# Attention heads stacked in the two row halves of TensorE, maxima read from PSUM two banks at a time

**Profiler page.** The page is one execution under the profiler, slowest core; times in us unless marked ns, Lnnn a source line. Parts: engine busy times, 40 slices in busy tenths (PEclk is TensorE's granted clock), DMA queues, the critical chain, the costliest instruction groups (busy, mean ns, idle before and its releaser), DMA issues. The chain is left out here.

```text
span 3529.3 us, 60870 instructions
## 1 busy us (share of the span) xinstructions
PE 3294.7 (93%) x19008; PEld 2223.8 (63%) x19008; DVE 2595.7 (74%) x5407; ACT 1502.1 (43%) x1911; POOL 507.1 (14%) x485
## 2 busy tenths in 40 slices
PE   6868999999999999999999999869999999999999
PEld 5644554554555555555555555458888888888888
DVE  7866776776777767777777777277777777777776
ACT  2312555555555555555555565622322222222221
POOL 5660100000010100000001000142111111111110
PEclk9976999999999999999999999989999999999999
DMA  5895322313322331331232231120000010010100
GB/s 188 290 242 78 52 45 49 61 30 56 55 42 43 54 66 33 55 55 35 51 55 44 47 50 40 36 72 25 25 31 26 28 40 25 25 31 25 38 12 13
DMA packets 190208, 200.26 MB, mean 57 GB/s; under 512 B 27952, under 2 KB 127664, under 8 KB 189872
## 3 DMA queue, kind: packets, MB, share of 16 engines
q1 hardware_dynamic: 189872, 196.06, 25.2%
HBM read 126.76 MB, written 69.21 MB: 56 GB/s over the span
## 5 line engine op out<-in xcount | busy, mean ns | idle before, releaser
L729 DVE TENSOR_REDUCE at_part<-at_psm 128x1 f32<-128x512 f32 (+2 forms) x1936 | 1242.5, 682 | 416.9 <-PE at_psm L784 295.3
L673 ACT ACTIVATE at_probs<-at_pss 128x1024 f32<-128x1024 f32 (+3 forms) x1280 | 1100.8, 896 | 915.5 <-PE at_pss L766 912.4
L784 PE MATMUL at_psm<-at_k,at_q 126*128 126x512 f32 (+3 forms) x2560 | 956.5, 421 | 35.2 <-DMA at_k<-k_lo 25.9
L766 PE MATMUL at_pss<-at_q,at_k 128*128 128x512 f32 (+3 forms) x2560 | 768.4, 386 | 74.4 <-DMA at_q<-m_all 50.9
L784 PEld LDWEIGHTS at_psm<-at_k,at_q 126*128 126x128 f32 x2560 | 486.2, 197 | 538.4 <-DVE at_part L729 385.6
L804 PE MATMUL at_pso<-at_probs,at_v 128*32 128x512 f32 (+3 forms) x5120 | 608.0, 547 | 0.1
L766 PEld LDWEIGHTS at_pss<-at_q,at_k 128*128 128x128 f32 x2560 | 459.7, 195 | 177.7 <-issue 67.8
L1031 ACT ACTIVATE fe_silu<-fe_psg 128x512 f32<-128x512 f32 x256 | 153.1, 598 | 896.2 <-PE fe_psu L1254 895.9
L664 POOL TENSOR_SCALAR_AFFINE_SELECT at_probs<-at_probs 128x512 f32<-128x512 f32 x256 | 163.2, 637 | 1857.7 <-ACT at_probs L673 1857.7
L1254 PE MATMUL fe_psg<-fe_x2s,fe_w_ex 128*128 128x512 f32 x1536 | 406.3, 399 | 20.9 <-DVE fe_h_f L1141 11.5
L1254 PE MATMUL fe_psu<-fe_x2s,fe_w_ex 128*128 128x512 f32 x1536 | 402.3, 396 | 0.0
(11 more groups left out here) (118 smaller groups left out, 1782.0 us busy)
## 6 DMA issues: line engine op xcount, KB each, us to landing
v_all<-pr_v SPq DMA_DIRECT2D x64, 256.0 KB, 4.2
at_q<-q_hi SPq DMA_DIRECT2D x128, 128.0 KB, 3.8
at_q<-q_lo SPq DMA_DIRECT2D x128, 128.0 KB, 4.9
at_k<-k_hi SPq DMA_DIRECT2D x128, 128.0 KB, 5.8
at_k<-k_lo SPq DMA_DIRECT2D x128, 128.0 KB, 6.2
at_v<-v_all SPq DMA_DIRECT2D x64, 256.0 KB, 3.9
pr_x<-in_L_attn_x_dram SPq DMA_DIRECT2D x16, 512.0 KB, 4.3
q_hi<-pr_qk_h SPq DMA_DIRECT2D x16, 512.0 KB, 2.8
```

The lines of the kernel that those rows point to most:

```text
L673: act.activation(probs[u % RING][:, 2 * half:2 * half + 2, first:], ps_s[half][:, :, first:], ACT.Exp, scale=HD ** -0.5).then_inc(exp_read ...
L729: dve.tensor_reduce(part[:, j, h:h + len(segments), i, c], ps_m[y % BANKS][:, first:first + len(segments) * width].rearrange("p (a n) -> p ...
L766: ins = pe.matmul(ps_s[half][:, h % 2, first:], k_st[k][:, h, kb * P:(kb + 1) * P], q_st[k][:, h, j * TILE + first:(j + 1) * TILE], start= ...
L784: ins = pe.matmul(ps_m[y % BANKS][:, first:first + width], q_st[k][0:KMAX, h, query:query + P], k_st[k][0:KMAX, h, c * TILE:c * TILE + wid ...
```

**Old kernel.**

| what | before |
|---|---|
| median of the timed runs | 3528.35 us |
| the profiled execution's span | 3529.3 us |
| TensorE (PE) busy, whole span | 3294.7 us (93%) |
| VectorE (DVE) busy | 2595.7 us (74%) |
| ScalarE (ACT) busy | 1502.1 us (43%) |
| PE busy from 1000 to 1600 us, inside attention | 570.93 of 600 us, granted clock 0.97 |
| DVE and ACT busy in the same stretch | 448.21 us and 336.71 us |

**Reference program.**

```python
q, k, v = (heads(layernorm(x) @ w + b) for w, b in ((wq, bq), (wk, bk), (wv, bv)))
scores = einsum("bhqd,bhkd->bhqk", q, k) / sqrt(16)
attn = softmax(where(causal, scores, lowest), axis=-1)
x = x + einsum("bhqk,bhkd->bhqd", attn, v) @ wo + bo
x = x + experts(layernorm(x))
```

**Patch.** Each head's stack loses one of its four slots and the filling rows: three slots of 16 rows and two rows for the maxima, 50 in all, with even heads on rows 0 to 49 and odd heads on rows 64 to 113. The buffers of queries and keys hold two heads per column range instead of one. The maxima are written into four banks, and VectorE reads two banks with one instruction; the order of the items is changed so that two successive cells are alike and, beside the diagonal, belong to opposite halves. A rows item now takes two banks, one of them empty. The scores use three banks in turn, one per head, and ScalarE takes one exponential per head instead of one per two heads.

```diff
+HALF = P // 2
+PAIRS_G = G // 2
+KMAX = 3 * HD
+KSCORE = KMAX + 2
+Q_STACK, K_STACK = (0, 0, 1), (0, 1, 0)
-KMAX = P - 2
-KSCORE = P
...
-BANKS = 3
-KMAX = P - 2
-KSCORE = P
-def max_items():
-    items = []
+BANKS = 4
+SBANKS = 3
+def max_cells():
+    cells = []
     for j in reversed(range(TILES_B)):
-        for h in range(0, G, 2):
-            for head in (h, h + 1):
-                items.append(("chunk", j, j, [(head, 3, 0, 4 * P)]))
-                items.append(("chunk", j, j, [(head, 2, 0, 3 * P), (head, 0, 3 * P, P)]))
-            pair = [(h, 1, 0, 2 * P), (h + 1, 1, 2 * P, 2 * P)]
-            items += [("chunk", j, j, [x]) for x in pair] if (j, h) == (0, 0) else [("chunk", j, j, pair)]
+        cells += [("chunk", j, j, [(h, 3, 0, 4 * P)]) for h in range(G)]
+        cells += [("chunk", j, j, [(h, 2, 0, 3 * P), (h, 0, 3 * P, P)]) for h in range(G)]
+        for h in range(2):
+            cells.append(("chunk", j, j, [(h, 1, 0, 2 * P), (h + 2, 1, 2 * P, 2 * P)]))
         for c in reversed(range(j)):
-            items += [("chunk", j, c, [(h, i, 0, TILE)]) for i in range(BLOCKS) for h in range(G)]
+            cells += [("chunk", j, c, [(h, i, 0, TILE)]) for i in range(BLOCKS) for h in range(G)]
     for j in range(TILES_B):
-        last = max(y for y, x in enumerate(items) if x[0] == "chunk" and x[1] == j)
-        items.insert(min(last + 1 + LATER, len(items)), ("rows", j))
-    return items
...
+def max_ops():
+    ops, y = [], 0
+    while y < NI:
+        if CELLS[y][0] == "chunk":
+            assert CELLS[y][:3] == CELLS[y + 1][:3] and widths(y) == widths(y + 1)
+        ops.append((y, y + 1))
+        y += 2
+    return ops
...
-        q_st = [sb(f"q{k}", [KSCORE, G, S], F32R) for k in range(2)]
-        k_st = [sb(f"k{k}", [KSCORE, G, S], F32R) for k in range(2)]
+        q_st = [sb(f"q{k}", [P, PAIRS_G, S], F32R) for k in range(2)]
+        k_st = [sb(f"k{k}", [P, PAIRS_G, S], F32R) for k in range(2)]
...
-        ps_s = [ctx.enter_context(nc.psum_tensor(f"at_pss{m}", [P, 2, TILE], F32)) for m in range(2)]
-        ps_m = [ctx.enter_context(nc.psum_tensor(f"at_psm{m}", [P, TILE], F32)) for m in range(BANKS)]
+        ps_s = ctx.enter_context(nc.psum_tensor("at_pss", [P, SBANKS, TILE], F32))
+        ps_m = ctx.enter_context(nc.psum_tensor("at_psm", [P, BANKS, TILE], F32))
...
-            for stack, halves in ((q_st[k], (q_hi, q_hi, q_lo, q_lo)), (k_st[k], (k_hi, k_lo, k_hi, k_lo))):
-                for slot, dram in enumerate(halves):
-                    sp.dma_start(stack[slot * HD:(slot + 1) * HD, :, cols].bitcast(F32),
-                                 dram[rows, cols].rearrange("(h r) n -> r h n", r=HD)).then_inc(landed[k][c], 16)
+            for stack, parts, slots in ((q_st[k], (q_hi, q_lo), Q_STACK), (k_st[k], (k_hi, k_lo), K_STACK)):
+                for a in range(2):
+                    for slot, part_n in enumerate(slots):
+                        first = a * HALF + slot * HD
+                        sp.dma_start(stack[first:first + HD, :, cols].bitcast(F32),
+                                     parts[part_n][rows, cols].rearrange("(p a r) n -> a r p n", a=2, r=HD)[a]).then_inc(landed[k][c], 16)
...
-                for half in range(2):
-                    act.wait_ge(score_psum, n * (2 * NU) + 2 * u + half + 1)
-                    act.activation(probs[u % RING][:, 2 * half:2 * half + 2, first:], ps_s[half][:, :, first:],
+                for h in range(G):
+                    act.wait_ge(score_psum, n * (G * NU) + G * u + h + 1)
+                    act.activation(probs[u % RING][:, h, first:], ps_s[:, (G * u + h) % SBANKS, first:],
...
+                    _, j, c, segments = CELLS[y]
+                    bank, many = y % BANKS, len(cells)
+                    dve.wait_ge(item_psum, n * NF + FILLED[y] + many - 1)
+                    if len(set(widths(y))) == 1 and len(segments) == 2:
+                        h, i, _, width = segments[0]
+                        first = i * G + h
+                        ins = dve.tensor_reduce(
+                            part[:, j, i * G:(i + 1) * G, c].rearrange("p (s a) -> p a s", s=2)[:, h:h + many],
+                            ps_m[:, bank:bank + many].rearrange("p a (s n) -> p a s n", n=width), AX_X, ALU.max)
                     else:
+                        h2, i2 = CELLS[cells[-1]][3][0][:2]
+                        apart = (i2 * G + h2) - (segments[0][1] * G + segments[0][0]) + (many == 1)
                         for h, i, first, width in segments:
-                            ins = dve.tensor_reduce(part[:, j, h, i, c:c + 1], ps_m[y % BANKS][:, first:first + width], AX_X, ALU.max)
-                        ins.then_inc(item_done, 1)
...
-                    pe.wait_ge(rows_landed[j], n * 16 + 16)
-                if not very_first:
-                    pe.wait_ge(exp_ready, n * (2 * NU) + (2 * u - 1 + half))
-                for h in (2 * half, 2 * half + 1):
-                    ins = pe.matmul(ps_s[half][:, h % 2, first:], k_st[k][:, h, kb * P:(kb + 1) * P],
-                                    q_st[k][:, h, j * TILE + first:(j + 1) * TILE], start=True, stop=True)
-                ins.then_inc(score_psum, 1)
-            def item(n, k, pair, y):
-                if y >= BANKS or not (isinstance(n, int) and n == 0):
-                    pe.wait_ge(item_done, n * NI + (y - BANKS + 1))
-                if ITEMS[y][0] == "rows":
-                    j = ITEMS[y][1]
+                    pe.wait_ge(rows_landed[j], n * 32 + 32)
+                for a in range(2):
+                    x, stack = G * u + 2 * half + a, slice(a * HALF, a * HALF + KSCORE)
+                    if not (very_first and x < SBANKS):
+                        pe.wait_ge(exp_ready, n * (G * NU) + max(x - SBANKS + 1, 0))
+                    pe.matmul(ps_s[:, x % SBANKS, first:], k_st[k][stack, half, kb * P:(kb + 1) * P],
+                              q_st[k][stack, half, j * TILE + first:(j + 1) * TILE], start=True, stop=True).then_inc(score_psum, 1)
+            def cell(n, k, pair, y):
+                bank = ps_m[:, y % BANKS]
+                if y >= BANKS:
+                    pe.wait_ge(item_done, n * NOPS + READ[y - BANKS])
+                elif not (isinstance(n, int) and n == 0):
+                    pe.wait_ge(item_done, n * NOPS + (READ[NI + y - BANKS] - NOPS))
+                if CELLS[y][0] == "empty":
+                    return
+                if CELLS[y][0] == "rows":
+                    j = CELLS[y][1]
                     pe.wait_ge(max_step, n * (TILES_B * MAX_STEPS) + (TILES_B - j) * MAX_STEPS)
-                    pe.transpose(ps_m[y % BANKS][:, 0:P], neg_max[:].rearrange("p j a n -> p (j a n)"), ident[:]).then_inc(item_psum, 1)
+                    pe.transpose(bank[:, 0:P], neg_max[:].rearrange("p j a n -> p (j a n)"), ident[:]).then_inc(item_psum, 1)
                     return
-                _, j, c, segments = ITEMS[y]
+                _, j, c, segments = CELLS[y]
                 if j == TILES_B - 1 and segments[0][:2] == ((0, 3) if c == j else (0, 0)):
                     pe.wait_ge(landed[k][c], pair * QUARTER + QUARTER)
                 for h, i, first, width in segments:
-                    query = (j * BLOCKS + i) * P
-                    ins = pe.matmul(ps_m[y % BANKS][:, first:first + width], q_st[k][0:KMAX, h, query:query + P],
-                                    k_st[k][0:KMAX, h, c * TILE:c * TILE + width], start=True, stop=c < j)
+                    query, stack = (j * BLOCKS + i) * P, slice(h % 2 * HALF, h % 2 * HALF + KMAX)
+                    ins = pe.matmul(bank[:, first:first + width], q_st[k][stack, h // 2, query:query + P],
+                                    k_st[k][stack, h // 2, c * TILE:c * TILE + width], start=True, stop=c < j)
                     if c == j:
-                        ins = pe.matmul(ps_m[y % BANKS][:, first + width - P:first + width], ident16[:], mask[:],
+                        ins = pe.matmul(bank[:, first + width - P:first + width], ident16[:], mask[:],
                                         start=False, stop=True)
                 ins.then_inc(item_psum, 1)
```

More of the change, by code:

```diff
@@ L398, in max_items @@
     for j in range(TILES_B):
-        last = max(y for y, x in enumerate(items) if x[0] == "chunk" and x[1] == j)
-        items.insert(min(last + 1 + LATER, len(items)), ("rows", j))
-    return items
[L404 to L408, removed]
-assert NI % BANKS == 0
+        last = max(y for y, x in enumerate(cells) if x[0] == "chunk" and x[1] == j)
@@ new lines, in max_cells, with widths @@
+        at = min(last + 1 + LATER, len(cells))
+        cells[at:at] = [("rows", j), ("empty",)]
+    return cells
+CELLS = max_cells()
+NI = len(CELLS)
+assert NI % BANKS == 0
+def widths(y):
+    return [x[3] for x in CELLS[y][3]]
+def max_ops():
[6 more added lines that the diff above has]
+    return ops
```

(94 more changed lines are left out.)

**After the run.** The kernel now needs 25.5% more time.

The changed kernel takes 4466.52 us (median of four runs, 4418.15 to 4531.12) against 3528.11 us before. The ratio is 1.2551, with a 95% interval of 1.252 to 1.2582; it is formed from the two faster of the four runs, since in the other two the clock was lower still, 0.705 and 0.711 against 0.732 and 0.730 over the span. The profiled execution spans 4416.3 us, 887.0 us more than before.

What follows compares the result with a forecast made beforehand. The prediction took TensorE to bound the attention stage. From 3528 us it took 143 for steady units and 30 for diagonal units, added 50 for masks: about 3405 us, 3240 to 3570 eight times in ten.

Steps and rivals of the forecast that it cites:

- fall from about 1.9 us to 0.95: Steady attention unit: if opposite array halves run at once, its eight score and maxima matmuls take 0.95 us instead of 1.9.
- the sum behind it: Whole kernel: 3528 less 143 for steady units, less 30 for diagonal units, plus 50 for masks, about 3405 us.
- The sentence on the other side: Attention matmuls: halves do not overlap, or each mask drains the array twice at 0.1 us; about 3640 us, slower 0.24.
- a unit of 2.75 us: Steady attention unit of four heads: about 2.75 us instead of 3.07 with the exponential wait, 143 us gained over 448 units.
- The masks: 1024 full-height mask matmuls among half-height ones: half of 0.1 us each, a cost of 50 us.
- The wait of the fourth head for the first head's exponential: Steady unit, three score banks: the fourth head's scores start about 1.0 us in, after matmul 0.25, handoff 0.15, exponential 0.60.

**Why the prediction was wrong.**

**Main cause.** The measured outcome, 4466.52 us instead of the forecast 3405, comes from TensorE's clock. Matmuls over 48 or 50 of the array's 128 rows let the granted clock fall to 1.2 GHz for about three quarters of the attention stage (mean 0.60 to 0.62). With every head on rows 0 to 49, no two of these matmuls overlapping and TensorE without a pause, the clock was 0.50 throughout and the kernel took 5239.27 us; the same program with the old stacks of 126 and 128 rows kept 0.99 and took 3605.34 us. A steady unit of four heads went from 3.07 to 4.92 us; if three quarters of the 448 such units paid that, it is an estimate of 0.75 x 448 x 1.85 = 620 us of the 887 by which the profiled execution grew. The rest was not split.

**The step that failed.** The prediction let the eight score and maxima matmuls of a unit "fall from about 1.9 us to 0.95". That step, and the sum behind it, took every duration from a stretch at full clock and kept that clock. In the steady stretch from 1200 to 1220 us the clock was 0.50 instead: the product with V, which the change leaves alone, took 1.87 us where the sum has 1.00. The sentence on the other side named missing overlap and drains at the masks (3640 us), not the clock. Yet the kernel before filled its stacks to row 126 with zeros against ones. Filling each half to its 64 rows in the same way raised the clock from about 0.61 to 0.77 in the changed kernel and cut its time to 4067.37 us.

The Trainium skill ("TensorE: Matmul & The Clock Gate", Part 1: The HAM clock gate) says that the gate is set by how busy TensorE has been. The trace does not agree with that as it stands: with every head on rows 0 to 49, TensorE was busy for 50.00 of 50.00 us, as the profile counts it, at a clock of 0.50.

**The overlap was right.** The prediction had matmuls in opposite halves run at once, for a unit of 2.75 us. At full clock two score matmuls in opposite halves take 0.24 us to the next start instead of 0.46, two maxima matmuls behind the product with V 0.34 us instead of 0.58, and a unit 2.84 us. The Trainium skill ("TensorEngine Tiling (Array Packing)", Theoretical Speedup) promises up to twice the speed for contractions of 64 rows or fewer; the trace agrees at full clock, with 0.24 against 0.46 us for two score matmuls. At the lower clock two take 0.43 us (1131.67 to 1132.10), so there the gain is gone.

**The masks were mis-sized.** The prediction put 0.05 us on each of 1024 full-height mask matmuls among half-height ones, 50 us in all: half of the 0.1 us that a turn from one layout of the array to another costs at the product with V. Its other side had 0.2 us a mask, which came close. The timelines of PE, first of the changed kernel and then of the kernel before, both at full clock, give the price:

```profile
1167.36 0.50 PE L808 MATMUL at_psm<-at_k,at_q 48*128 48x512 f32 x1
1167.79 0.23 PE L811 MATMUL at_psm<-at_mask,at_ident 128*128 128x128 bf16 x1
1167.95 0.39 PE L787 MATMUL at_pss<-at_q,at_k 50*128 50x256 f32 x2
```

```profile
1209.87 0.47 PE L784 MATMUL at_psm<-at_k,at_q 126*128 126x512 f32 x1
1210.19 0.23 PE L787 MATMUL at_psm<-at_mask,at_ident 128*128 128x128 bf16 x1
1210.23 0.71 PE L766 MATMUL at_pss<-at_q,at_k 128*128 128x512 f32 x2
```

A 512-column maxima matmul with its mask takes 0.59 us (1167.36 to 1167.95) where it took 0.36 (1209.87 to 1210.23). That is 0.23 us more. The medians over all such pairs at full clock agree: 0.42 against 0.19 us at 128 columns, 0.53 against 0.30 at 384 and 0.59 against 0.37 at 512. 1024 of them make an estimate of 236 us. Steady units save 448 x 0.23 = 103 us, so by this estimate the changed kernel would not have been faster at full clock either. The Trainium skill ("TensorEngine Tiling (Array Packing)", Key Properties) says that a change of tiling mode drains TensorE, and these rows agree.

The estimate against a gain holds for the changed kernel as a whole, and no half-height kernel ran wholly at full clock. Adding up the median distances between starts at full clock over the 708 matmuls of a group gives 121 us for the kernel before, but 116 us for one with its banks and exponentials and with row halves filled to 64 rows. For the changed kernel it is an estimate of 126 us or more: 182 of the 708 are taken from its form filled to 64 rows, and 84 that both ran at the lower clock alone are put at half of their time there. So row halves without the other parts could still win if something held the clock. As measured, with the clock at 0.87 to 0.90, that kernel took 3611.12 us and lost.

**Banks and exponentials.** The wait of the fourth head for the first head's exponential was foreseen and is there. With the full-height stacks of before, the new banks, order and exponentials kept the clock and made the kernel 81 us slower (3605.34 against 3524.23 us). Under half-height stacks they go with more: 3800.71 us at a clock of about 0.76 with the row halves alone, 4466.52 us with everything. Exponentials shortened to 32 columns, which removes the 97.4 us of waits, gave 4151.60 us at a clock of 0.65. What makes up the rest between that and 0.76 under the old banks, be it the order of the cells or the paired reads, was not separated and stays open.

**What to carry to other kernels.**

Before a matmul is cut to fewer rows, ask what the clock will do, and look for filling in the old kernel that has no use in the arithmetic: here such filling held part of the clock. Compare an instruction that the change leaves alone (here the product with V, 1.00 us before and 1.87 us after) to tell a slower clock from a slower schedule. And where matmuls of different array layouts alternate, price each turn from the timeline before counting what the overlap saves.

**What the runs showed of the hardware.**

A TensorE that hardly pauses can still be held at 1.2 GHz: at 48 and 50 rows a matmul, 597 us busy of 600 went with a granted clock of 0.50. Rows that hold only zeros count for the clock: 62 and 64 rows in place of 48 and 50 raised it from about 0.61 to 0.77 in the changed kernel, and from about 0.76 to between 0.87 and 0.90 with the banks and exponentials of before. A full-height mask of 128 columns behind a maxima matmul cost 0.23 us more among half-height matmuls than among full-height ones, both at full clock.
